# A spline stage of a graph network: both sides of the last axis in one contraction

### What is the reference?

```python
def spline_basis(pseudo):                 # pseudo: [E, 3], KS = 5 knots an axis
    pos = pseudo * (KS - 1)
    i0 = jnp.clip(jnp.floor(pos), 0, KS - 2).astype(jnp.int32)
    frac = pos - i0
    basis = jnp.prod(jnp.where(combos[None] == 1, frac[:, None, :], 1.0 - frac[:, None, :]), axis=-1)
    idx = jnp.sum((i0[:, None, :] + combos[None]) * strides, axis=-1)
    return basis, idx                     # 8 corners of the edge's cell

def spline_conv(x, row, col, basis, idx, W, b):
    z = jnp.einsum('ni,kio->nko', x, W).reshape(N * K, Fout)
    msg = jnp.einsum('es,eso->eo', basis, z[col[:, None] * K + idx])
    out = jax.ops.segment_sum(msg, row, num_segments=N)
    return out / jnp.maximum(deg, 1.0)[:, None] + b

h = jax.nn.elu(spline_conv(h, row, col, basis, idx, stn2_w, stn2_b))   # 64 -> 64
```

### Which lines change?

- The four corners of one side of the last axis lie in partitions 0 to 63, those of the other side in 64 to 127. The source rows of an edge are first multiplied by its two weights of that axis (VectorE, 128x256), turned as 128 columns for each of the pair's two groups, and contracted 128 deep with 4 corner matrices (256 columns) in place of 64 deep with 8 (512 columns).
- ScalarE copies a group's weights in one instruction of 128 rows (before: two of 64 rows), and 256 turned columns in place of 128.
- VectorE's multiplication by the basis is 128x512 in place of 128x1024; the sum over corners is two additions (128x256 and 128x128) in place of one reduction of 128x1024.
- Of the 3,125 columns of a count block ScalarE casts 2,340, VectorE 785. The weighting of a pair stands on VectorE's list two pairs ahead of its messages.
- The weight load goes in 8 transfers in place of 2; banks and small buffers move.

```diff
+    SHARE = N * 3 // 16 * 4
...
 # TensorE
             def turn_rows(b):
 
-                pe.wait_ge(x_landed[b % XR], 16 * (b // XR) + 16)
+                pe.wait_ge(x_weighted, b + 1)
                 if b >= 2:
                     pe.wait_ge(x_copied, b - 1)
                 c = (2 + b % 2) * BANK
-                pe.transpose(PS[:, c:c + P], xrow[:, b % XR].rearrange("p u f -> p (u f)"),
-                             ident[:, :]).then_inc(x_turned, 1)
+                for u in range(2):
+                    mm = pe.transpose(PS[:, c + u * P:c + u * P + P],
+                                      xside[:, b % 2, u].rearrange("p s f -> p (s f)"), ident[:, :])
+                mm.then_inc(x_turned, 1)
...
                 for u in range(2):
-                    c = (GSUM0 + 2 * (b % 2) + u) * BANK
-                    half = slice(u * H, (u + 1) * H)
-                    pe.matmul(PS[:, c:c + 8 * H], xT[half, b % 2, :], wcell[half, b % 2, :], start=True,
+                    c = (GSUM0 + b % 2) * BANK + 4 * H * u
+                    pe.matmul(PS[:, c:c + 4 * H], xT[:, b % 2, u * P:(u + 1) * P], wcell[:, b % 2, u], start=True,
                               stop=True).then_inc(x_mm, 1)
...
 # ScalarE
                 for u in range(2):
-                    half = slice(u * H, (u + 1) * H)
-
-                    for q, (off, k) in enumerate(((0, 0), (KS * KS - CELLS + 1, CELLS - 1))):
-                        cp = nc.scalar.copy(wcell[half, b % 2, 4 * H * q:4 * H * q + 4 * H].rearrange("i (a f) -> i a f", a=2),
-                                            wboth[half, bass.ds(at[u] + off, 2 * KS), :]
-                                            .rearrange("i (a k) o -> i a (k o)", a=2)[:, :, k * H:(k + 2) * H])
+                    cp = nc.scalar.copy(wcell[:, b % 2, u].rearrange("i (a n) -> i a n", a=2),
+                                        wboth[:, bass.ds(at[u], 2 * KS), :]
+                                        .rearrange("i (a k) o -> i a (k o)", a=2)[:, :, 0:2 * H])
                 cp.then_inc(w_copied, 1)
...
-                nc.scalar.copy(xT[:, b % 2], PS[:, c:c + P]).then_inc(x_copied, 1)
+                nc.scalar.copy(xT[:, b % 2], PS[:, c:c + 2 * P]).then_inc(x_copied, 1)
...
-                nc.scalar.copy(ring[i % 2], cring[i % RING]).then_inc(a_float, 1)
+                nc.scalar.copy(ring[i % 2][:, 0:SHARE], cring[i % RING][:, 0:SHARE]).then_inc(a_float, 1)
...
 # VectorE
+            def weighted_rows(b):
+
+                dve.wait_ge(x_landed[b % XR], 16 * (b // XR) + 16)
+                if b >= 2:
+                    dve.wait_ge(x_turned, b - 1)
+                V.tensor_tensor(xside[:, b % 2],
+                                xrow[:, b % XR].unsqueeze(2).broadcast_to([P, 2, 2, H]),
+                                ends2[:, 2 * b:2 * b + 2, :].unsqueeze(3).broadcast_to([P, 2, 2, H]),
+                                ALU.mult).then_inc(x_weighted, 1)
+
             def messages(b):
 
                 h = b % 2
-                c = (GSUM0 + 2 * h) * BANK
+                c = (GSUM0 + h) * BANK
                 dve.wait_ge(x_mm, 2 * b + 2)
-                V.tensor_tensor(xprod[:, h], PS[:, c:c + 2 * BANK].rearrange("p (u c f) -> p u c f", u=2, f=H),
-                                basis2[:, 2 * b:2 * b + 2, :].unsqueeze(3).broadcast_to([P, 2, 8, H]),
+                V.tensor_tensor(xprod[:, h], PS[:, c:c + BANK].rearrange("p (u c f) -> p u c f", u=2, f=H),
+                                sides2[:, 2 * b:2 * b + 2, :].unsqueeze(3).broadcast_to([P, 2, 4, H]),
                                 ALU.mult).then_inc(x_read, 1)
                 dve.wait_ge(x_read, b + 1)
+                TT(xprod[:, h, :, 0:2, :], xprod[:, h, :, 0:2, :], xprod[:, h, :, 2:4, :], ALU.add)
                 if b >= XS:
                     dve.wait_ge(x_sent[b % XS], 32 * (b // XS))
-                V.tensor_reduce(xmsg[:, b % XS], xprod[:, h].rearrange("p u c f -> p u f c"), AX.X,
+                V.tensor_tensor(xmsg[:, b % XS], xprod[:, h, :, 0, :], xprod[:, h, :, 1, :],
                                 ALU.add).then_inc(x_msg, 1)
                 dve.wait_ge(x_msg, b + 1)
 
+            def count_floats(i):
+
+                if i == 0:
+                    for n in range(GS):
+                        dve.wait_ge(h_spread[n], 16 * len(range(n, G2 // GT, GS)))
+                dve.wait_ge(c_loaded[i % RING], 32 * (i // RING) + 32)
+                if i >= 2:
+                    dve.wait_ge(a_used, i - 1)
+                V.tensor_copy(ring[i % 2][:, SHARE:N], cring[i % RING][:, SHARE:N]).then_inc(a_float_v, 1)
+
             def laced(k):
 
+                if k == 0:
+                    weighted_rows(0)
+                    weighted_rows(1)
+                    count_floats(0)
                 for j in range(NJ):
+                    if k * NJ + j + 1 < COUNTS:
+                        count_floats(k * NJ + j + 1)
                     for b in LACE[k * NJ + j]:
+                        if b + 2 < NPAIR:
+                            weighted_rows(b + 2)
                         messages(b)
```

More of the change, by code:

```diff
@@ L129, in gnn_kernel @@
         basis = basis_all[:, 0:G * 8].rearrange("p (g c) -> p g c", c=8)
-        basis2 = basis_all[:].rearrange("p (g c) -> p g c", c=8)
+        ends2 = basis_all[:, 0:2 * G2].rearrange("p (g s) -> p g s", s=2)
+        sides2 = basis_all[:, 2 * G2:6 * G2].rearrange("p (g q) -> p g q", q=4)
         cdst, crow = sb("cdst", [P, G2], I32), sb("crow", [P, G2], I32)
@@ L173, in gnn_kernel @@
         assert ZT + 2 * BANK <= ZS and 2 * ZS <= U * 8 * H + 2 * N
-        xprod = arena[:, 0:4 * 8 * H].rearrange("p (h u c f) -> p h u c f", h=2, u=2, c=8)
+        xprod = arena[:, 0:2 * 8 * H].rearrange("p (h u c f) -> p h u c f", h=2, u=2, c=4)
+        xside = arena[:, 2 * 8 * H:3 * 8 * H].rearrange("p (h u s f) -> p h u s f", h=2, u=2, s=2)
+        xT = arena[:, 3 * 8 * H:4 * 8 * H].rearrange("p (h n) -> p h n", h=2)
         X0 = 4 * 8 * H
-        xT = arena[:, X0:X0 + 2 * P].rearrange("p (h n) -> p h n", h=2)
-        xmsg = arena[:, X0 + 2 * P:X0 + 2 * P + XS * 2 * H].rearrange("p (s u f) -> p s u f", s=XS, u=2)
-        X1 = X0 + 2 * P + XS * 2 * H
+        xmsg = arena[:, X0:X0 + XS * 2 * H].rearrange("p (s u f) -> p s u f", s=XS, u=2)
+        X1 = X0 + XS * 2 * H
         xrow = arena[:, X1:X1 + XR * 2 * H].rearrange("p (s u f) -> p s u f", s=XR, u=2)
@@ L188, in gnn_kernel @@
         near2 = arena[:, Y1:Y1 + G2 * 3].rearrange("p (g c) -> p g c", c=3)
-        sides2 = arena[:, Y1 + G2 * 3:Y1 + G2 * 7].rearrange("p (g q) -> p g q", q=4)
-        Y2 = Y1 + G2 * 7
+        Y2 = Y1 + G2 * 3
         hrow = arena[:, Y2:Y2 + GS * GT * H].rearrange("p (s t f) -> p s t f", s=GS, t=GT)
@@ L222, in gnn_kernel @@
         wbuf = wb[0:H, :].rearrange("i (k o) -> i k o", o=H)
-        wcell = iota16[:, BANK:BANK + 4 * 8 * H].bitcast(F32).rearrange("p (h n) -> p h n", h=2)
+        wcell = iota16[:, BANK:BANK + 4 * 8 * H].bitcast(F32).rearrange("p (h u n) -> p h u n", h=2, u=2)
         wboth = wb[:].rearrange("i (k o) -> i k o", o=H)
@@ L291, in gnn_kernel @@
         x_landed = [sem(f"x_landed{n}") for n in range(XR)]
-        x_turned, x_copied = sem("x_turned"), sem("x_copied")
+        x_weighted, x_turned, x_copied = sem("x_weighted"), sem("x_turned"), sem("x_copied")
         w_copied = sem("w_copied")
@@ L307, in gnn_kernel @@
         c_loaded = [sem(f"c_loaded{n}") for n in range(RING)]
-        a_float = sem("a_float")
+        a_float, a_float_v = sem("a_float"), sem("a_float_v")
         t_used = sem("t_used")
@@ L428, in _ @@
             sp.wait_ge(blocks_ready, 1)
-            for u in range(2):
-                sp.dma_start(wboth[u * H:(u + 1) * H], stn2_w.rearrange("k i o -> i k o")).then_inc(loaded_z, 16)
+            knots_of = stn2_w.rearrange("(a k) i o -> k i a o", k=KS)
+            for g in range(2):
+                for c in range(CELLS):
+                    sp.dma_start(wboth[g * H:(g + 1) * H, KS * KS * c:KS * KS * (c + 1), :],
+                                 knots_of[c + g]).then_inc(loaded_z, 16)
             sp.wait_ge(h_ready, 1)
@@ L456, in _ @@
                     sp.wait_ge(a_float, i - RING + 1)
+                    sp.wait_ge(a_float_v, i - RING + 1)
                 for p0, p1 in ((0, 112), (112, NP)):
@@ L462, in _ @@
                     sp.wait_ge(a_float, COUNTS - m % 2)
+                    sp.wait_ge(a_float_v, COUNTS - m % 2)
                 else:
@@ L756, in blocks @@
                 if k == 0:
-                    pe.wait_ge(loaded_z, 32)
+                    pe.wait_ge(loaded_z, 2 * CELLS * 16)
                     turn_rows(0)
@@ L763, in blocks @@
                         pe.wait_ge(a_float, i + 1)
+                        pe.wait_ge(a_float_v, i + 1)
                     else:
@@ L890, in build @@
             def build():
-                pe.wait_ge(loaded_z, 48)
+                pe.wait_ge(loaded_z, 2 * CELLS * 16 + 16)
```

(9 more changed lines are left out.)

### Where does the old version spend its time?

How to read it: one execution, slowest core, us unless ns; L and a number is a source line. 1 busy time by engine, 2 the same in 40 slices (tenths; PEclk the granted TensorE clock), 3 DMA queues, 4 the chain that set the end, 5 groups by cost and what they waited for, 6 DMA issues and landing times.

```text
span 4756.0 us, 67641 instructions
## 1 busy us (share of the span) xinstructions
PE 2916.1 (61%) x15973; PEld 1949.7 (41%) x15974; DVE 3144.9 (66%) x5505; ACT 1106.5 (23%) x1871; POOL 2616.4 (55%) x2557
## 2 busy tenths in 40 slices
PE   2444086566888888866666666769844777633333
PEld 2223085455665666632222212226643555423332
DVE  7999977665666667656666687872342444466666
ACT  0000000000111111138889844430012333200000
POOL 1477878777603777733333344430017777177776
PEclk9555555777999999988999987876656887655555
DMA  4000003001223433386677697979604877533333
GB/s 162 2 4 4 3 3 53 2 2 29 71 63 79 116 115 113 114 139 177 183 188 192 179 234 181 232 175 217 154 16 147 259 252 248 169 96 95 92 96 84
DMA packets 247031, 563.60 MB, mean 119 GB/s; under 512 B 103628, under 2 KB 149071, under 8 KB 222805
## 3 DMA queue, kind: packets, MB, share of 16 engines
q1 hardware_dynamic: 116968, 429.84, 31.3%
q0 software_dynamic: 87696, 89.40, 9.5%
q10 hardware_dynamic: 42192, 42.22, 3.9%
HBM read 323.96 MB, written 237.25 MB: 118 GB/s over the span
## 4 chain that ended last, share of the span: by engine, by line
POOL 17%; issue 10%; PE 10%; DVE 6%; DMA 6%; ACT 4%; ACTq 3%; SPq 0%; DVEq 0%; POOLq 0%
POOL arena L603 9%; POOL basis L588 7%; DMA arena<-rows_h 4%; PE PS L849 3%; ACT iota L994 3%; PE PS L770 2%; ACTq L985 2%; DVE arena L1447 1%; DVE arena L1441 1%; ACTq L1001 1%; DMA tab_z<-arena 1%; PE PS L798 1%; PE PS L906 1%; PE PS L750 1%; PE PS L808 1%
## 5 line engine op out<-in xcount | busy, mean ns | idle before, releaser
L564 POOL DMA_INDIRECT msgs<-arena,crow x456 | 436.5, 957 | 654.4 <-DVE arena L1447 584.0
L713 PE MATMUL PS<-arena 128*125 x4032 | 655.6, 307 | 65.5 <-issue 26.3
L588 POOL DMA_INDIRECT basis<-tab_t,row x416 | 403.2, 969 | 497.9 <-DMA tab_t<-t 371.4
L576 POOL DMA_INDIRECT arena<-tab_h,cdst x456 | 434.3, 953 | 350.2 <-DVEq L1119 145.7
L713 PEld LDWEIGHTS PS<-arena 128*125 x4032 | 514.9, 138 | 197.2 <-issue 190.1
L603 POOL DMA_INDIRECT arena<-tab_z,row x416 | 449.7, 1081 | 216.1 <-issue 126.4
L542 POOL DMA_INDIRECT rows_dram<-acc,early x392 | 445.2, 1136 | 199.1 <-issue 123.3
L551 POOL DMA_INDIRECT rows_cell<-wide,early x392 | 426.3, 1088 | 123.8 <-issue 123.8
L1447 DVE TENSOR_REDUCE arena<-arena 128x128 f32<-128x1024 f32 x228 | 445.8, 1955 | 7.8
L865 PE MATMUL PS<-wb 128*125 128x32 f32 x832 | 195.7, 398 | 391.0 <-DVEq L1634 391.0
L770 PE MATMUL PS<-arena,cur 125*32 125x448 f32 (+1 forms) x2268 | 312.3, 610 | 200.1 <-ACT arena L1019 156.9
(11 more groups left out here) (267 smaller groups left out, 4911.7 us busy)
## 6 DMA issues: line engine op xcount, KB each, us to landing
tab_z<-arena SPq DMA_DIRECT2D x100, 1120.0 KB
arena<-adjw SPq DMA_DIRECT2D x37, 1367.2 KB
hT<-adj SPq DMA_DIRECT2D x63, 683.6 KB
wide<-adj SPq DMA_DIRECT2D x62, 683.6 KB
adjw<-acc SPq DMA_DIRECT2D x125, 273.4 KB
wide<-adjw SPq DMA_DIRECT2D x19, 1367.2 KB
hT<-adjw SPq DMA_DIRECT2D x19, 1367.2 KB
adj<-acc SPq DMA_DIRECT2D x125, 136.7 KB
```

Source lines behind the costliest of these rows:

```text
L564: nc.gpsimd.indirect_dma_start(out=msgs, out_offset=bass.IndirectOffsetOnAxis(ap=crow[:, 2 * b + u:2 * b + u + 1], axis=0), in_=xmsg[:, b ...
L576: nc.gpsimd.indirect_dma_start(out=hrow[:, n % GS, t, :], out_offset=None, in_=tab_h, in_offset=bass.IndirectOffsetOnAxis(ap=cdst[:, g:g + ...
L588: nc.gpsimd.indirect_dma_start(out=trow[:, g, :], out_offset=None, in_=tab_t, in_offset=bass.IndirectOffsetOnAxis(ap=row2[:, g:g + 1], axi ...
L713: mm = pe.matmul(PS[0:NP, at:at + HW], asrc[:, bass.ds(slot * (4 * LW) + l * LW, NP)], ahot[:, bass.ds(slot * (2 * HW) + n * HW, HW)], sta ...
```

### How fast was the old version?

| | |
|---|---|
| median of 3 runs | 4768.13 us |
| the profiled execution, its own time | 4757.8 us |
| its span in the trace | 4756.0 us |
| mean granted TensorE clock | 0.747 |
| TensorE matmul busy | 2916.1 us (61%) |
| VectorE busy | 3144.9 us (66%) |
| ScalarE busy | 1106.5 us (23%) |
| GpSimd busy | 2616.4 us (55%) |
| L994, ScalarE, weights copied | 912 x 400 ns |
| L1441, VectorE, products times basis | 228 x 1224 ns |
| L1447, VectorE, corners added | 228 x 1955 ns |
| L770, TensorE, matrix blocks | 2268 records, 312.3 us |
| L750, TensorE, knot products | 912 records, 277.2 us |

### Did it help?

Change in run time: -2.8%.

| | before | after |
|---|---|---|
| median | 4763.5 us (4 runs, 4756.5 to 4770.9) | 4630.3 us (4 runs, 4620.6 to 4640.6) |
| ratio, 95% interval | | 0.9721 [0.9693, 0.9748] |
| span of the profiled execution | 4756.0 us | 4625.9 us |

A forecast was written before the change was run, and what follows sets the result against it. ScalarE paced the count rounds; after the change four resources lie close together at 3.4 to 3.5 us a block, while DMA bounds the two weighted rounds. 4768 - 130 (count rounds) - 20 (weighted) = 4618 us; predicted 4620, range 4580 to 4680.

The forecast's parts named there:

- ScalarE's list of instructions: Count rounds: ScalarE sets the pace, 4.5 us a block with its pair, busy 98.6 of 100 us.
- The size in the count rounds: Five rounds with counts: 3.4 to 3.5 us a block, 1.05 us less in 125 blocks, about 130 us.
- ScalarE's new list: Count block after the change: copies 0.72 us, cast 2.1, turned columns about 0.36, together 3.2 us.
- both parts: DMA in count rounds: 0.79 of 4.5, 3.5 us a block, partly fetched ahead while a round ends.
- VectorE's load: Count block: loses 2.0 us reduction and half the 1.22 us product, gains weighting, additions and cast: about 2.7 us.
- the two weighted rounds with pairs: VectorE's load falls by over a third, DMA stays full; its lapses go, 10 us a round, 20 in all.
- everything behind these rounds: The last weighted round and all that follows it: no change in time.
- The other side: VectorE's in-order waits for landed rows stall all engines with DMA nearly full: 4790 us; chance of slower 0.03.

### Why was the prediction right?

It forecast 4620 us in a range of 4580 to 4680; the measured median is 4630.3 us, from 4763.5 us, a ratio of 0.9721 [0.9693, 0.9748].

**The main cause: ScalarE's list of instructions got shorter in the five rounds with counts.** In the kernel before a block of counts and its pair of edge groups cost ScalarE 1.43 us for four weight copies, 0.27 us for the turned rows and 2.80 us for the cast, and the pitch of a block was 4.45 us, with ScalarE busy 98.6 of 100 us. Afterwards the same list is about 2.9 us, and these rounds gave 127 us of the gain. That this is what counted, and not the halved products or the dropped reduction, was shown from both sides. With the contraction alone, the whole cast being left to ScalarE, the kernel took 4654.7 us; with the weight copies cut into 64-row pieces on top of that it took 4783.8 us, above the kernel before, although TensorE and VectorE kept the savings of the contraction. And with a quarter of the cast moved to VectorE as the only change, VectorE's list grew and the kernel still fell to 4693.1 us. The shorter products and sums weren't useless: in that last run VectorE, with messages every 3.73 us, was as full as ScalarE, with a cast every 3.79, and they made the room for the cast.

**The size in the count rounds was right.** The prediction said about 130 us for the five rounds, at 3.4 to 3.5 us a block; the profiled execution gave 127 us (102 in the last four rounds and 25 up to the end of the one ahead of them), with a mean pitch of 3.4 us: 98 us a round less some 12 us for its end, over 25 blocks. It held because the limit wasn't taken from ScalarE's new list (3.2 us by the prediction) but from what came next: a DMA share of 0.79 at a pitch of 4.45 us is 3.5 us of transfers a block. With half of the count loads left out a round fell from 98 to 88 us, and TensorE ran block on block at 2.86 us (the prediction had 2.9). So DMA sets the changed kernel's count rounds, though not all of each: a round starts with blocks at 2.9 us, out of what was loaded ahead, and goes over to blocks at about 3.75 us, with DMA at a share of 1.02. The prediction had named both parts but priced DMA's at 3.5 us; that the mean came out at 3.4 is in part luck.

DMA also explains why the parts don't add up: alone the contraction brings 109 us (ratio 0.9771) and the cast 70 us (0.9854), 179 in sum, and both together 133. In the rounds with counts they bring 102 and 74 us alone and 127 together, but 180 together once half of the count loads is left out.

**VectorE's load was overestimated, at no cost.** It was put at about 2.7 us a block (the terms that the prediction lists add up to 2.6), and is 2.4. The largest error was the cast, taken from a row with two input tensors (991 ns for 800 columns) as 0.9 us for 785 columns; it took 0.57 us. The Trainium skill, "VectorE: DVE Perf Modes", section "The perf-mode tier table (the rule you actually need)", has fp32 copies with one source in SBUF run at twice the rate of operations with two; it lists no cast from 16-bit integers, but the two rows of this case, 0.73 ns a column against 1.24, point the same way.

**ScalarE's new list was overestimated a little.** The prediction added durations to 3.2 us. The pitch in a stretch with data at hand was 2.9 us, as each instruction there begins 0.1 us or more before the one ahead ends. With the contraction alone and the whole cast on ScalarE this was plain: 3.57 us of pitch where the durations sum to 3.9.

**In the two weighted rounds with pairs, the mechanism was right and the size uncertain.** VectorE, busy 90 of 100 us there in one window, lost 147 us of work over the two rounds, and the prediction gave only 20 us to it, because DMA was full (a share of 1.03 in that window). The first profile shows 441.6 to 421.4 us, just that; but five executions of kernels with the contraction and unaltered weighted loads lie at 421 to 434 us, 429 on average, against 439 and 442 in the two without it, so the likelier size is 11 us. That DMA is the limit was shown by leaving out half of the weighted loads: 325.7 us for the two. What the engines wait for there isn't the matrix itself but the source rows of the pairs, 128 us of the two rounds on VectorE, as their transfers share the full DMA engines; in the run with half of the loads that wait is gone.

**Not in the sum.** The prediction had everything behind these rounds unchanged. In the first profile 17 us were lost there. Eight of them, in the third weighted round, went with the granted clock of one execution (0.59; in a second one of the same kernel it was 0.66 and the round took 286.1 us, as before the change). The other nine lie in the stage of gathers and scatters behind it. All six profiled executions with the contraction took 4 to 13 us longer there than the kernel before, and the cause isn't known.

**The other side didn't come.** The prediction's way to a slower kernel was that VectorE, waiting in order for rows that come by DMA, would stall all engines. In the weighted rounds it does wait: over 140 us of them (2660 to 2800 us) VectorE waited 58 us for rows, and over both rounds the transfers of rows are the largest part of the chain of waits. But TensorE had waited 52 us for the same rows before; it now waits 103 us for VectorE's weighting of them, and these rounds still didn't get longer. So the waits are there, although rows are asked for 8 pairs ahead, but they are the waits for a full DMA that were there before, longer because the work between them is shorter.

### What carries over to other kernels?

Find the engine without idle time in the stage itself, and count its instructions, not only its elements: a 64x256 copy took 400 ns and a 128x256 copy 405 ns, so packing the same data across all partitions halved that work, and undoing this alone gave back the whole gain of the contraction. Then bound the new pace by the DMA share times the old pitch, and take the bound as a low one: it gave 3.5 us here, and with DMA full a block took 3.75. Two changes that shorten the same lists add up only until such a bound is met. Where DMA was at 0.92 of a stage, taking 147 us of work off VectorE brought 10 to 20 us.

### What did the runs show of the hardware?

- ScalarE's copies cost by columns, not by partitions: 400 ns for 64x256, 405 ns for 128x256, 2.15 us for 2,340 columns, 2.80 us for 3,125. The Trainium skill, "ScalarE: Activation LUTs", section "What ACT_TABLE_LOAD costs", has 186 ns + 0.833 ns a column without a pointer operand, for tiles of 128 rows; by estimate that makes 399 ns for 256 columns, 2135 for 2,340 and 2789 for 3,125, and the trace agrees.
- ScalarE's instructions overlapped by about 0.1 us and more with the contraction alone and in the changed kernel, where all have 128 or 125 rows. Four 64-row copies that went from lower to upper half in turn didn't overlap among themselves (1.65 us for four of 400 ns), and in the kernel before, where two of the lower half were followed by two of the upper, they did in part (1.43 us). In both of these kernels the copy of turned rows and the cast behind it didn't overlap either, though they have 128 and 125 rows. Whether the halves or the register instructions between do this wasn't tried.
- The granted clock of a stage moved with TensorE's waits and also without them. In the two weighted rounds with pairs it was 0.76 with TensorE busy 275 of 421 us, and 0.88 with half of the weighted loads left out, with TensorE busy 246 of 326 us, at the same instructions. Two executions of one kernel had 0.59 and 0.66 in the same third weighted round, 8.8 us apart.
- DMA's busy time wasn't the same for the same work: four rounds with counts had a share of 0.67 of 501.7 us before, that is 336 us for 89 MB, and 0.89 of 399.8 us after, 356 us for 90 MB. A bound from the old share comes out low by that much.
